# A 16 KB on-chip buffer carried through five stages, with each stage's first tiles loaded by the stage before it

**Profile.** How to read it: one execution, slowest core, us unless ns; L and a number is a source line. 1 busy time by engine, 2 the same in 40 slices (tenths; PEclk the granted TensorE clock), 3 DMA queues, 4 the chain that set the end, 5 groups by cost and what they waited for, 6 DMA issues and landing times. The chain is left out here.

```text
span 2975.8 us, 37949 instructions
## 1 busy us (share of the span) xinstructions
PE 2828.6 (95%) x14416; PEld 2320.9 (78%) x14416; DVE 1313.6 (44%) x1695; ACT 1020.3 (34%) x1432; POOL 233.7 (8%) x373
## 2 busy tenths in 40 slices
PE   8999999999999999999699999999798999999787
PEld 6888887888788888888588888888676887887565
DVE  4322213257121541111455555554341698998543
ACT  3222212245111441111443443443333444444353
POOL 2411110001000100000100000000000101110000
PEclk9999999999999999999899999999898999999889
DMA  5544342334213332211511111110886434433130
GB/s 178 170 166 142 118 152 71 102 106 131 74 48 105 127 112 76 78 49 61 156 58 57 56 56 55 44 49 25 221 226 177 141 114 126 129 120 115 69 120 15
DMA packets 177803, 312.09 MB, mean 105 GB/s; under 512 B 17074, under 2 KB 82626, under 8 KB 177476
## 3 DMA queue, kind: packets, MB, share of 16 engines
q1 hardware_dynamic: 141860, 189.41, 21.7%
q0 software_dynamic: 35872, 121.74, 11.8%
HBM read 211.46 MB, written 99.62 MB: 105 GB/s over the span
## 5 line engine op out<-in xcount | busy, mean ns | idle before, releaser
L474 PE MATMUL enc_acc<-enc_src_hi,enc_w_hi 128*128 128x512 f32 x2048 | 800.4, 391 | 19.5 <-DVE enc_w_lo L339 11.4
L475 PE MATMUL enc_acc<-enc_src_lo,enc_w_hi 128*128 128x512 f32 x2048 | 798.2, 390 | 0.0
L478 PE MATMUL enc_acc<-enc_src_hi,enc_w_lo 128*128 128x512 f32 x2048 | 631.7, 390 | 0.0
L339 DVE TENSOR_TENSOR enc_w_lo<-enc_w_stage,enc_w_hi 128x512 fp32r<-128x512 f32 x256 | 177.0, 693 | 939.7 <-ACT enc_w_hi L240 939.6
L240 ACT ACTIVATE enc_w_hi<-enc_w_stage 128x512 fp32r<-128x512 f32 x256 | 162.0, 634 | 988.0 <-PE enc_acc L478 986.8
L474 PEld LDWEIGHTS enc_acc<-enc_src_hi,enc_w_hi 128*128 128x128 f32 x2048 | 385.3, 188 | 107.2 <-issue 18.2
L478 PEld LDWEIGHTS enc_acc<-enc_src_hi,enc_w_lo 128*128 128x128 f32 x2048 | 385.0, 188 | 80.4
L475 PEld LDWEIGHTS enc_acc<-enc_src_lo,enc_w_hi 128*128 128x128 f32 x2048 | 385.4, 188 | 79.3
L858 PE MATMUL att_ps<-att_s_hi,att_w_hi 128*128 128x512 f32 x512 | 204.7, 400 | 23.9 <-DVE att_w_lo L735 22.7
L859 PE MATMUL att_ps<-att_s_lo,att_w_hi 128*128 128x512 f32 x512 | 200.9, 392 | 0.0
L860 PE MATMUL att_ps<-att_s_hi,att_w_lo 128*128 128x512 f32 x512 | 200.6, 392 | 0.0
(11 more groups left out here) (217 smaller groups left out, 4010.9 us busy)
## 6 DMA issues: line engine op xcount, KB each, us to landing
enc_w_stage<-w_enc SPq DMA_DIRECT2D x256, 256.0 KB, 2.7
pre<-enc_out_stage POOLq DMA_DIRECT2D x128, 256.0 KB, 2.7
enc_src_stage<-pre POOLq DMA_DIRECT2D x32, 512.0 KB, 3.6
att_stage<-pre SPq DMA_DIRECT2D x64, 256.0 KB, 4.6
mixed<-att_out_st SPq DMA_DIRECT2D x32, 512.0 KB, 3.1
out_stage<-mixed SPq DMA_DIRECT2D x128, 128.0 KB, 4.8
attn<-out_out_st SPq DMA_DIRECT2D x16, 1024.0 KB, 4.8
int_stage<-attn SPq DMA_DIRECT2D x32, 512.0 KB, 3.9
```

The source lines that it names most:

```text
L339: dve.tensor_tensor(w_lo[:, k % RING, :], w_stage[:, k % RING, :], w_hi[:, k % RING, :].bitcast(F32), ALU.subtract).then_inc(w_ready, 1)
L474: pe.matmul(acc[:, 2 * mt + h, :], hi, src_hi[:, k, cols], start=k == 0, stop=False)
L475: pe.matmul(acc[:, 2 * mt + h, :], hi, src_lo[:, k, cols], start=False, stop=False)
L478: last = pe.matmul(acc[:, 2 * mt + h, :], lo, src_hi[:, k, cols], start=False, stop=k == KT - 1)
```

**Timings so far.**

| what | value |
|---|---|
| median of three runs | 2979.38 us (2978.84 to 2981.22) |
| the profiled execution | 2977.52 us, span 2975.8 us |
| TensorE (PE) busy | 2828.6 us, 95% of the span |
| VectorE, ScalarE, GpSimd busy | 1313.6, 1020.3, 233.7 us |
| device memory traffic | 105 GB/s over the span |
| ScalarE rounding a 128x512 tile (L240) | 634 ns |
| VectorE subtracting a 128x512 tile (L339) | 693 ns |
| TensorE in the slice of 74 us that holds the change from encoders to attention | 6 tenths busy (9 in most others) |

**Reference program.**

```python
# batch 1024; N = 4 tokens of D = 512; H = 8 heads of HD = 64; all float32
def enc(x, W1, b1, g, be, W2, b2):                 # two of them: real (er) and imaginary (ei)
    h = gelu(layernorm(x @ W1.T + b1, g, be))      # 2048 -> 2048
    return (h @ W2.T + b2).reshape(B, N, D)        # 2048 -> 2048 = 4 tokens x 512
sr, si = enc(x, er...), enc(x, ei...)
qr, kr, vr = heads(sr @ Wq_r.T + bq_r), ...        # and qi, ki, vi from si
ar = qr kr + qi ki;  ai = qi kr - qr ki            # over the 4 tokens of one sample
w = softmax(sqrt(ar**2 + ai**2 + 1e-8) * HD**-0.5)
attn_r = (w vr) @ Wo_r.T + bo_r;  attn_i = (w vi) @ Wo_i.T + bo_i
R = attn_r int_Wr[n] - attn_i int_Wi[n];  I = attn_r int_Wi[n] + attn_i int_Wr[n]
f = cos(phase between tokens i and j) * strength[i, j]       # strength gathered from 4 tables
sup = normalise(sum over i, j of f * (R_j, I_j))             # B x 512, real and imaginary
mr = sup_r Mr.T - sup_i Mi.T;  mi = sup_r Mi.T + sup_i Mr.T
z = gelu(layernorm(sqrt(mr**2 + mi**2) @ post_W.T + post_b))
h = relu(concat([z, x]) @ W_top1 + b_top1);  h = relu(h @ W_top2 + b_top2);  y = h @ W_top3
```

**Change tried.** A buffer `carry` of 16 KB per partition lives through the whole kernel, and every block's stage buffer is a view of it. The last steps of a block load the first tiles of the next one into it, and attention's Q and K weights are laid out by output tile instead of by input tile.

- Encoders load 8 tiles for attention (`ATT_START[:8]`); attention's first chunk computes the real Q and K of two output tiles, then the imaginary ones.
- Attention loads the real half of chunk 0 and its weights for the output projection, which splits its first tiles in pieces of 512 columns.
- The output projection loads the first two inputs of interference, and its first `top` tiles.
- Interference loads `half_sup` into the weight slots of token 2 once that token is done, splits measurement tiles 0 and 1 before it takes the last token, tiles 2 and 3 one step sooner, and leaves the head's four states in `carry`; the last of them is never stored.

```diff
+ATT_START = ([("w", 0, QR)] + [("s", 0, kt) for kt in range(DK)] + [("w", 0, KR), ("w", 1, QR), ("w", 1, KR)]
+             + [("s", 1, kt) for kt in range(DK)] + [("w", mt, j) for mt in range(2) for j in (QI, KI)]
+             + [("w", mt, j) for mt in range(2, DK) for j in (QR, QI, KR, KI)]
+             + [("v", e, kt) for e in range(2) for kt in range(DK)])
...
@@ encoders, GpSimd
+            pool.wait_ge(stored, 16 * 8 * (TURNS[1] + 1))
+            pool.wait_ge(src_ready, 3 * KT)
+            for i, (kind, a, b) in enumerate(ATT_START[:8]):
+                slot = keep["carry"][:, i, :]
...
+                    pool.dma_start(slot, io["w_qk"][a, b]).then_inc(gathered, 16)
             with pool.Fori(TURNS[1] + 1, GROUPS) as g:
                 store(g)
@@ attention
-        stage = m.sb("stage", [P, 4, D])
+        stage = keep["carry"]
...
+            sp.wait_ge(split_done, W_TILES + 8 * CHUNKS)
+            for i in range(2):
+                sp.wait_ge(stored[i], 16 * (1 + 2 * (CHUNKS - 1)))
+            for odd in range(2):
+                for blk in range(BLK):
+                    sp.dma_start(stage[odd * HD:(odd + 1) * HD, 0:DK, blk * P:(blk + 1) * P],
+                                 out[0, blk, 0:HD, odd::2, :]).then_inc(once_in, 16)
+            sp.dma_start(stage[:, DK:2 * DK, :], io["w_o"][0]).then_inc(once_in, 16)
             for blk in range(BLK):
                 store(CHUNKS - 1, blk)
...
+            sp.wait_ge(once_in, 32 + 16 * (2 * BLK + 1))
...
@@ attention, VectorE
                 evacuate(c, 0)
-                if s_place(c, 0) is not None:
-                    for t in range(4 * DK, W_TILES):
-                        split_w(t)
...
+                if first(c):
+                    split_range(range(EARLY, 2 * EARLY))
+                evacuate(c, 1)
...
@@ attention, TensorE
             def chunk(c):
-                project(c, 0)
-                for mt in range(1, 4):
+                if first(c):
+                    project(c, 0, (QR, KR))
+                    project(c, 1, (QR, KR))
+                    project(c, 0, (QI, KI))
+                    project(c, 1, (QI, KI))
+                else:
+                    project(c, 0)
+                    project(c, 1)
+                scores(c, 0)
+                for mt in range(2, 4):
                     project(c, mt)
                     scores(c, mt - 1)
@@ out_proj, ScalarE
             for r in range(2):
-                act.wait_ge(w_in[r], 16)
-                act.activation(w_hi[:, r, :, :], w_stage(r), ACT.Identity).then_inc(hi_done, 1)
-                split_x(0, r)
+                if r:
+                    act.wait_ge(second_in, 16 * 9)
+                for raw, hi, lo, kt in pieces(r):
+                    act.activation(hi[:, r, kt, :], raw[:, kt, :], ACT.Identity).then_inc(hi_done, 1)
@@ out_proj, SyncE
+            for n in range(2):
+                sp.dma_start(stage[:, 0, 2 * n:2 * n + 2, :], dst[0, :, n].rearrange("r p x -> p r x")
+                             ).then_inc(next_in, 16)
+            sp.dma_start(top[:, 0, :, :].bitcast(F32),
+                         scratch["top_x"][0, :, :, 0:BANK].rearrange("s p b -> p s b")).then_inc(next_in, 16)
+            sp.dma_start(top[:, 1, :, :].bitcast(F32), scratch["top_w"][0].rearrange("s p d -> p s d")
+                         ).then_inc(next_in, 16)
             store(CHUNKS - 1)
@@ interference, SyncE
-            store_top(1)
-            sp.wait_ge(ready, TILES)
+            sp.wait_ge(ready, TILES - 1)
             sp.wait_ge(stored, 16 * (HC + 1))
             for c in range(HC):
-                sp.dma_start(half_sup[:, c, :, :], dst[c]).then_inc(half_in, 16)
+                sp.dma_start(half_sup[c], dst[c]).then_inc(half_in, 16)
+            store_top(1)
             load_meas(2)
             load_meas(3)
+            sp.wait_ge(w_split, W_LOADS + 3)
+            sp.wait_ge(stored, 16 * (CHUNKS - 1))
+            sp.dma_start(stage[:, 0, :, :], dst[HC]).then_inc(half_in, 16)
             store(CHUNKS - 2)
-            store(CHUNKS - 1)
...
@@ interference, ScalarE, last chunk (VectorE likewise)
+                if last(c):
+                    for t in range(M_TILES):
+                        split_meas(t)
                 take(c, 3)
                 inverse(c, 3)
...
                 else:
-                    for t in range(M_TILES):
-                        split_meas(t)
                     x_part(RE)
+                    split_meas(2)
@@ head
-        sup = m.sb("sup", [P, HC, 2, D])
+        sup = keep["carry"][:, :, :].rearrange("p (c r) d -> p c r d", c=HC)
...
-            for c in range(HC):
-                sp.dma_start(sup[:, c, :, :], src[HC + c]).then_inc(sup_in, 16)
...
-            pe.wait_ge(sup_in, 16 * HC)
             turn(RE)
             turn(IM)
```

More of the change, by code:

```diff
@@ L516, in attention @@
     W_TILES = 6 * DK
+    START = len(ATT_START)
+    EARLY = 8
     with ExitStack() as ctx:
         m = Mem(nc, ctx, "att_")
-        stage = m.sb("stage", [P, 4, D])
+        stage = keep["carry"]
         w_hi = m.sb("w_hi", [P, 6, DK, D], F32R)
@@ L563, in attention, with place, order, kept @@
         out = scratch["mixed"]
[L566 to L573, removed]
+        def place(*tile):
+            return ATT_START.index(tile)
+        def order(c, mt, j):
+            if first(c) and mt < 2:
+                return 4 * (j % 2) + 2 * mt + j // 2
+            return 4 * mt + j
+        def kept(part, i):
+            kind, a, b = ATT_START[i]
+            if kind == "s":
+                return tokens(part[1][:, a, b, :])
+            if kind == "w":
+                return part[0][:, b, :, a * P:(a + 1) * P]
+            return part[0][:, VR + a, b, :]
+        def raw(i):
+            slot = stage[:, i if i < EARLY else i % 4, :]
+            if ATT_START[i][0] == "s":
+                return in_tokens(slot)
+            if ATT_START[i][0] == "w":
+                return slot.rearrange("p (k d) -> p k d", k=DK)
+            return slot
         def first(c):
@@ L588, in _, with load_start, load_s @@
             sp.sem_inc(stored[1], 16)
[L589 to L594, removed]
+            sp.dma_start(qk_bias[:, :, :], io["b_qk"]).then_inc(once_in, 16)
+            sp.dma_start(v_bias[:, :], io["b_v"]).then_inc(once_in, 16)
+            def load_start(i):
+                kind, a, b = ATT_START[i]
+                sp.wait_ge(split_done, i - 3 if i >= EARLY + 4 else i - EARLY + 1)
+                slot = stage[:, i % 4, :]
+                if kind == "s":
+                    load_s(0, a, b, slot, tile_in[i % 4])
+                elif kind == "w":
+                    sp.dma_start(slot, io["w_qk"][a, b]).then_inc(tile_in[i % 4], 16)
+                else:
+                    sp.dma_start(slot, io["w_v"][a, b]).then_inc(tile_in[i % 4], 16)
+            def load_s(c, e, kt, slot, landed):
+                src = s_src[8 + 4 * e:12 + 4 * e, kt, :, bass.ds(c * CB, CB)].rearrange("n p b -> p n b")
+                sp.dma_start(slot.rearrange("p (n b) -> p n b", n=NT), src).then_inc(landed, 16)
             def load(c, tiles):
                 for t in tiles:
[L598 to L605, removed]
+                    sp.wait_ge(split_done, W_TILES + 8 * c + t - 3)
+                    load_s(c, t // DK, t % DK, stage[:, t % 4, :], tile_in[t % 4])
             def store(c, blk):
@@ L609, in store @@
                 sp.dma_start(out[c, blk], out_st[:, blk % 2, :, :]).then_inc(stored[blk % 2], 16)
[L611 to L616, removed]
+            for i in range(EARLY, START):
+                load_start(i)
             with sp.Fori(0, CHUNKS - 1) as c:
@@ L683, in evacuate_v, with split_range @@
                                ACT.Copy).then_inc(bank_free[v % 4], 1)
+            def split_range(mt):
+                for i in {1: range(16, 20), 2: range(20, 24), 3: range(24, START)}[mt]:
+                    split_start(i)
             def chunk(c, last_chunk):
                 evacuate(c, 0)
-                if s_place(c, 0) is not None:
-                    for t in range(4 * DK, W_TILES):
-                        split_w(t)
                 for mt in range(1, 4):
+                    if first(c):
+                        split_range(mt)
                     evacuate(c, mt)
@@ L709, in chunk @@
                         split_s(c + 1, t)
[L711 to L718, removed]
+            for i in range(2 * EARLY):
+                split_start(i)
             act.wait_ge(set_up, 3)
@@ L730, in _, with split_start @@
                               ALU.add).then_inc(set_up, 1)
[L731 to L736, removed]
+            dve.wait_ge(once_in, 32)
+            def split_start(i):
+                dve.wait_ge(hi_done, i + 1)
+                dve.tensor_tensor(kept((w_lo, s_lo), i), raw(i), kept((w_hi, s_hi), i).bitcast(F32),
+                                  ALU.subtract).then_inc(split_done, 1)
             def split_s(c, t):
```

(162 more changed lines are left out.)

52 lines of the change are left out of this document (29 added, 23 removed).

**Effect.** Faster: a run takes 1.6% less time than it did.

| | before | changed |
|---|---|---|
| median | 2979.11 us (2978.74 to 2981.22, 4 runs) | 2932.70 us (2930.11 to 2935.15, 4 runs) |
| profiled execution | 2977.52 us, span 2975.8 us | 2933.23 us, span 2931.5 us |

The ratio is 0.9843, 95% interval 0.9826 to 0.9860: 46.4 us less. Parts 1 and 2 of the page after show how little the totals move: TensorE's busy time falls by 2.4 us only, from 2828.6. The columns of part 1 are busy time, share of the span and number of instructions.

What follows compares the result with a forecast made beforehand. TensorE, busy in 95% of the span with matmuls unchanged, was taken as the bound; shorter idle gaps summed to 42 us off 2979.4, less a little for new waits in attention's first chunk: 2939 us, between 2930 and 2951.

Steps and rivals of the forecast that it cites:

- Attention: Start of attention: tiles already in place and a shorter wait for the imaginary inputs save 6 and 4 us, sum 10.
- second gap: In attention, where the imaginary inputs are awaited: shrinks by an estimated 4 us, VectorE still having eight tiles to split.
- the first 6: Before attention's first product: with tiles in place TensorE begins near 1439.3 instead of 1445.3 us, 6 us sooner.
- Output projection: Before its first product: splitting begins at 2088.6 us, TensorE at 2090.8 instead of 2101.9, 11 us saved.
- Interference: Before interference: the 14.2 us wait for the first `top` tiles keeps store and block end, estimated half; 7 us saved.
- Measurement: Before and in measurement: first product 2 us sooner, as ScalarE is held; sooner splits take about 5 off 8.2; sum 7.
- Head: Before the head: of 11.6 us waiting for the states, the end of the block keeps about 4; 7 us saved.
- The strongest way to the other side: At four block ends: prefetches queue behind last stores, land about 10 us late, giving 2985 us; slower given chance 0.02.

**Why the prediction was right, and where it was not.**

The time was inside the range (2932.7 us; forecast 2939, 2930 to 2951), and the main cause is the one forecast: TensorE idles less where blocks meet, because the first tiles are already on chip. With every early load put back into the block that uses it, and all else left as changed, the kernel took 2960.4 us: the ratio rises from 0.9843 to 0.9947, 31 of some 46 us (27 against a second measurement of the changed kernel). What such a kernel still gains over the one before, 16 us, comes from order, smaller first pieces and sooner splits.

- Attention, forecast 10 us: 6 from tiles being in place at its start, 4 from a shorter second gap. Measured 4.2 before the first product and 6.8 after it, 11 in all. That the sum came out near was luck. The step that failed is the cause of the first 6: with these loads alone put back into attention the idle time was 13.2 us (13.7 with all early loads put back) against 13.0 with them early and 17.2 before. What shortened it is the order: the first product now needs one weight tile, cut by output columns, and one input tile, where all four real input tiles came ahead of the first weight tile. The new layout of the weights and the new order were not parted. The early loads do save time after the bias has come, as forecast: TensorE begins 2.3 us behind it, and 4.4 with the loads put back. But they cost nearly as much, which the forecast put at nothing: eight more GpSimd transfers moved a 3.2 us pause of GpSimd into the encoders' last stores, so attention's bias load went out 8.6 us after the last encoder product instead of 6.7. Issued from SyncE, the same loads left 11.1 us of idle time, 6.1 less than before. The Trainium skill, "DMA: Bandwidth & Descriptors", section "SWDGE vs HWDGE vs iDMA", sends plain transfers to SyncE or ScalarE rather than GpSimd; the idle times here agree, by 1.9 us, while the medians of the two kernels aren't clearly apart.
- The second gap, a stop of 4.7 us for the imaginary inputs and the weights behind them, was forecast to give 4 us; 6.8 were gained behind the first product. TensorE's idle time behind its first product fell by 3.4 us, from 7.9 to 4.5; a new wait of 1.8 us in the reordered first chunk is already taken off. The term left out is the clock: after the stop TensorE ran again at the lower of its two levels (granted clock 0.50, 1.2 GHz), most of its products starting 0.43 us apart, and ten of them took 4.6 us where ten take 2.3 at 2.4 GHz. Before there were two such stretches at the start of attention, after the change one; that is about 2 us. The remaining 1 to 2 us were not traced. The Trainium skill, "TensorE: Matmul & The Clock Gate", section "Wait — 56ns, not 53.3ns?", gives 426.7 ns for 512 columns at 1.2 GHz; the trace agrees.
- Output projection, forecast 11 us: 11.6 measured. The mechanism was right: the bias load and the first splits stay, the loading of the first tiles goes. Loads and pieces share it: 7.2 us by early loads alone, 3.1 by pieces of 512 columns alone. Of this 0.8 us was given back inside the block, where TensorE waited 2.4 us for the second chunk's input.
- Interference, forecast 7 us as half of the wait of 14.2 for its first `top` tiles: 8.7 measured. The half was mis-sized. What stays is 5.6 us, the last eviction (0.7) and the 4.8 us from the issue of the last 1 MB store to the first product.
- Measurement, forecast 2 us from sooner transposes and 5 from sooner splits: 1.7 and 5.5 measured, and for the reason given, that ScalarE is held by the store of the top part. With that part staged elsewhere, so that ScalarE need not wait 5.9 us for its store, the first product came 6.0 us sooner. The two terms aren't independent: ScalarE now rounds two measurement tiles (2.0 us) before it takes the last token, and with every early load put back the first measurement product came 1.0 us later behind the last projection than before the change. So sooner transposes are worth 2.7 us there, of which the new order takes 1.0.
- Head, forecast 7 us for the loading of its states: 7.75 measured, the idle time now 3.8 us. From its first product to the end the head took 1.7 us longer in this profile (143.3 against 141.7), but in five other profiles of kernels with the same head it took 141.2 to 143.6 us, so no cost is shown there.
- The strongest way to the other side, early loads that land about 10 us late and hold up four ends of blocks, didn't come true at three of them: from the last product to the next block's first instruction on SyncE or TensorE it took 4.8, 5.6 and 3.8 us, as before. At the fourth, the encoders', it appeared in small: 1.9 us, by the pause in the stores, not by a late landing.

**What to carry to other kernels.**

At a change of stage, part the idle time of the bottleneck engine into what must stay (last eviction, last store, end of the block) and what is loading and splitting; the 14.2 us before interference could fall only to 5.6. Ask of each first product how few tiles it needs: at attention order and layout alone brought 4.0 of the 4.2 us measured before the first product, and at the output projection pieces of a quarter alone brought 3 us. Look also at the queue that is to carry an early load, and at who still waits behind the wait that goes: transposes that began 10 us sooner were worth 1.7 us, until a buffer shared with a store was parted, which brought 6.0 more.

**What the runs showed of the hardware.**

The encoders end with trains of eight 256 KB stores on GpSimd. In the last two, stores are issued 0.7 to 0.9 us apart, but one of the two trains breaks off for about 3 us after its fourth store. In the kernel before, this fell into the second-last train (2.7 us), where nothing waits for it; with eight more loads on GpSimd it fell into the last (3.2 us). So it was in all four kernels profiled with these loads on GpSimd, and in none of the four without them there. What makes the pause was not found; that the eight loads move it is shown.
